# Spline distances folded on ScalarE for tile 1, a plain first copy of the picked queries, and a new order of steps

### What is the reference?

```python
def _b_splines(x, grid):                       # cubic, 8 bases for each of 256 inputs
    x = x[..., None]
    bases = ((x >= grid[:, :-1]) & (x < grid[:, 1:])).astype(x.dtype)
    for k in range(1, SPLINE_ORDER + 1):
        bases = (x - grid[:, :-(k + 1)]) / (grid[:, k:-1] - grid[:, :-(k + 1)]) * bases[..., :-1] + ...
    return bases
...
base = jax.nn.silu(x2) @ base_w.T
spl = _b_splines(x2, grid).reshape(x2.shape[0], -1) @ scaled_sw.reshape(D_MODEL, -1).T
...
def _moa(x, ...):                              # 8 heads, each token uses 2 of them
    gates = _topk_gates(x @ gate_w, KA)
    q = (jnp.einsum('bsd,edh->bseh', x, q_w) + q_b) * HD ** (-0.5)
    k = x @ k_w + k_b
    v = x @ v_w + v_b
    scores = jnp.einsum('bqeh,bkh->beqk', q, k)          # + relative positions
    p = jax.nn.softmax(scores, axis=-1)
    ctx = jnp.einsum('beqk,bkh->bqeh', p, v)
    out = jnp.einsum('bqeh,ehd,bqe->bqd', ctx, o_w, gates)
```

### Which lines change?

In tile 1 the fold of the spline distances moves: ScalarE computes f = |2 - f| and then f = relu(2 - f), in place, where VectorE computed min(4 - f, f). Tile 0 keeps the operation of VectorE. In both tiles ScalarE copies the queries of head 0 into both ranks, and VectorE overwrites them with predicated copies for the other seven heads instead of eight. The steps of PE, DVE and ACT stand in a new order in most stages (the first two memsets of GpSimd are exchanged too). Of the order the diff shows the lines around the spline stage and stage d.

```diff
@@ -92,61 +92,63 @@
 GATE_B, GATE_F = 1, 2
 
 
+FOLD_ON_SCALAR = (1,)
+
+
 ORDER = {
     "PE": """
...
-        c_probs:1/1 c_scores:3/1 c_residual/1 c_values:0/1 c_values:1/1 c_probs:2/1 kan_base/0 c_probs:3/1
...
-        kan_idle:0/0 kan_idle:0/1 kan_idle:1/0 d_turn/0 kan_base/1 d_values_gate/0 d_keys/0 d_query:0/0 d_query:1/0
-        kan_mm:0/1 kan_mm_lower:0/1 kan_mm:1/1 kan_mm_lower:1/1 d_one_hot/0 d_picked/0 kan_idle:1/1 d_turn/1
-        d_rel:0/0 d_rel:1/0 d_values_gate/1 d_query:0/1 d_keys/1 d_query:1/1 d_one_hot/1 d_scores/0 scores_idle:0/0
-        d_columns/0 d_picked/1 d_probs:0/0 d_probs:1/0 d_values:0/0 d_rel:0/1 d_rel:1/1 d_values:1/0 d_columns/1
...
+        c_values:3/0 c_result/0 c_scores:0/1 c_scores:1/1 c_probs:0/1 c_residual/1 kan_turn/0 c_scores:2/1
+        c_probs:1/1 c_scores:3/1 c_values:0/1 c_values:1/1 c_probs:2/1 kan_base/0 c_probs:3/1 c_values:2/1
...
+        kan_idle:0/1 kan_idle:1/0 d_turn/0 kan_base/1 d_keys/0 d_values_gate/0 d_query:0/0 d_query:1/0 d_one_hot/0
+        kan_mm:0/1 kan_mm_lower:0/1 kan_mm:1/1 kan_mm_lower:1/1 d_picked/0 kan_idle:1/1 d_rel:0/0 d_turn/1 d_rel:1/0
+        d_values_gate/1 d_query:0/1 d_keys/1 d_query:1/1 d_one_hot/1 d_scores/0 scores_idle:0/0 d_picked/1
+        d_probs:0/0 d_probs:1/0 d_columns/0 d_values:0/0 d_rel:0/1 d_rel:1/1 d_columns/1 d_values:1/0 heads_idle:0/0
...
     "DVE": """
...
-        d_turn/0 kan_within:0/1 kan_within:1/1 d_values_gate/0 d_best/0 kan_spline:0/1 kan_lower:0/1 kan_spline:1/1
-        kan_lower:1/1 d_one_hot/0 d_pick:0/0 d_pick:1/0 src_stats/1 moa_norm/1 d_turn/1 d_rel/0 d_values_gate/1
-        d_best/1 d_gates/0 d_one_hot/1 d_pick:0/1 d_pick:1/1 d_scores:0/0 d_scores:1/0 d_probs/0 d_factors/0
...
+        kan_silu/1 d_turn/0 d_values_gate/0 d_best/0 d_one_hot/0 kan_spline:0/1 kan_lower:0/1 kan_spline:1/1
+        kan_lower:1/1 d_pick:0/0 d_pick:1/0 src_stats/1 d_gates/0 moa_norm/1 d_turn/1 d_rel/0 src_norm/1
+        d_values_gate/1 d_best/1 d_one_hot/1 d_pick:0/1 d_pick:1/1 d_scores:0/0 d_scores:1/0 d_gates/1 d_probs/0
+        d_factors/0 d_rel/1 src_norm/0 d_spread:0/0 d_spread:1/0 d_heads/0 d_scores:0/1 d_scores:1/1 d_out/0
...
     "ACT": """
...
-        kan_silu/1 kan_distance:0/1 d_turn/0 kan_distance:1/1 kan_squares:0/1 kan_squares:1/1 d_keys/0 d_one_hot/0
-        d_picked/0 d_turn/1 d_gates/0 d_rel/0 d_keys/1 d_one_hot/1 d_columns/0 d_scores:0/0 d_scores:1/0 d_picked/1
...
+        kan_silu/1 kan_distance:0/1 d_turn/0 kan_fold:0/1 kan_squares:0/1 kan_distance:1/1 d_keys/0 kan_fold:1/1
+        kan_squares:1/1 d_pick/0 d_gates/0 d_one_hot/0 d_picked/0 d_turn/1 d_rel/0 d_pick/1 d_keys/1 d_gates/1
+        d_one_hot/1 d_scores:0/0 d_scores:1/0 d_picked/1 d_columns/0 d_probs/0 d_spread:0/0 d_rel/1 d_spread:1/0
...
@@ -221,6 +223,7 @@
         thresholds = sb("thresholds", [P, E0])
         class_bias = sb("class_bias", [P, CLASSES])
         inner_bias = sb("inner_bias", [P, 1])
+        two = sb("two", [P, 1])
 
         def w(name):
             a, n = PACK[name]
@@ -297,6 +300,9 @@
             n = KGROUP * C * P
             a = (4 * q + k) * n
             return ROOM_K[t][:, a:a + n].rearrange("p (b n) -> p b n", b=KGROUP)
+
+        def inner_side(t):
+            return clipped if t in FOLD_ON_SCALAR else within
 
         def late(a, n):
             return [ROOM_K[t][:, a:a + n] for t in range(T)]
@@ -373,6 +379,7 @@
         pv_copied, pv_turned = signal("pv_copied", "ACT", "c_result"), signal("pv_turned", "PE", "c_result")
         tanh_half, silu_ready = signal("tanh_half", "ACT", "kan_silu"), signal("silu_ready", "DVE", "kan_silu")
         distance, within = signal("distance", "ACT", "kan_distance"), signal("within", "DVE", "kan_within")
+        folded, clipped = signal("folded", "ACT", "kan_fold"), signal("clipped", "ACT", "kan_fold")
         squares = signal("squares", "ACT", "kan_squares")
         spline_made, lower_made = signal("spline_made", "DVE", "kan_spline"), signal("lower_made", "DVE", "kan_lower")
         less_made = signal("less_made", "DVE", "spline_less")
@@ -387,6 +394,7 @@
         oht_mm, oht_ready = signal("oht_mm", "PE", "d_one_hot"), signal("oht_ready", "ACT", "d_one_hot")
         dgt_mm, dgt_ready = signal("dgt_mm", "PE", "d_columns"), signal("dgt_ready", "ACT", "d_columns")
         qd_mm, picked = signal("qd_mm", "PE", "d_query"), signal("picked", "DVE", "d_pick")
+        first_pick = signal("first_pick", "ACT", "d_pick")
         qs_mm, qs_ready = signal("qs_mm", "PE", "d_picked"), signal("qs_ready", "ACT", "d_picked")
         rel_mm = signal("rel_mm", "PE", "d_rel")
         rel_low, rel_high = signal("rel_low", "DVE", "d_rel"), signal("rel_high", "ACT", "d_rel")
@@ -1003,11 +1011,23 @@
                                                 bias=class_bias[:, k:k + 1])
                 last.then_inc(distance.sem, 1)
 
+            def kan_fold(t, q):
+                act.wait_ge(*distance.at(t, q + 1))
+                f = spline_buf(t, q, 0)
+                nc.scalar.activation(f, f, ACT.Abs, scale=-1.0, bias=two[:, :]).then_inc(folded.sem, 1)
+                act.wait_ge(*folded.at(t, q + 1))
+                nc.scalar.activation(f, f, ACT.Relu, scale=-1.0, bias=two[:, :]).then_inc(clipped.sem, 1)
+
             def kan_squares(t, q):
-                act.wait_ge(*within.at(t, q + 1))
+                act.wait_ge(*inner_side(t).at(t, q + 1))
                 f = spline_buf(t, q, 0)
                 nc.scalar.activation(spline_buf(t, q, 1), f, ACT.Square, scale=-0.5 ** 0.5, bias=inner_bias[:, :])
                 nc.scalar.activation(spline_buf(t, q, 2), f, ACT.Square, scale=(1 / 6) ** 0.5).then_inc(squares.sem, 1)
+
+            def d_pick(t):
+                act.wait_ge(*qd_mm.at(t, 1))
+                nc.scalar.activation(QS[t], PS[t][:, 0, 0:HD].rearrange("p (a h) -> p a h", a=1).broadcast_to((P, RANKS, HD)),
+                                     ACT.Copy).then_inc(first_pick.sem, 1)
 
             def d_keys(t):
                 act.wait_ge(*kd_mm.at(t, 1))
@@ -1073,9 +1093,9 @@
                 "b_turn": plain_turn(COL_B), "b_spread": b_spread, "up": up,
                 "c_turn": plain_turn(COL_C), "c_query": c_query, "c_scores": c_scores, "c_probs": c_probs, "c_result": c_result,
                 "kan_turn": first_half_turn(COL_KAN, lambda t: XK[t][:, 0:P], "ln_g", "ln_b"),
-                "halve_base": halve_base, "kan_silu": kan_silu, "kan_distance": kan_distance, "kan_squares": kan_squares,
+                "halve_base": halve_base, "kan_silu": kan_silu, "kan_distance": kan_distance, "kan_fold": kan_fold, "kan_squares": kan_squares,
                 "d_turn": first_half_turn(COL_MOA, lambda t: XT[t][:, 0, :], "ln1_w", "ln1_b"),
-                "d_keys": d_keys, "d_gates": d_gates, "d_one_hot": d_one_hot, "d_columns": d_columns, "d_picked": d_picked,
+                "d_pick": d_pick, "d_keys": d_keys, "d_gates": d_gates, "d_one_hot": d_one_hot, "d_columns": d_columns, "d_picked": d_picked,
                 "d_rel": d_rel, "d_scores": d_scores, "d_probs": d_probs, "d_spread": d_spread, "d_heads": d_heads,
                 "f_turn": first_half_turn(COL_FF, lambda t: XT[t][:, 0, :], "ln2_w", "ln2_b"),
                 "f_spread": f_spread, "f_up": f_up})
@@ -1318,7 +1338,7 @@
 
             def kan_spline(t, q):
                 f, inner, outer = (spline_buf(t, q, k) for k in (0, 1, 2))
-                dve.wait_ge(*within.at(t, q + 1))
+                dve.wait_ge(*inner_side(t).at(t, q + 1))
                 dve.wait_ge(*squares.at(t, q + 1))
                 keep(t, v.tensor_tensor(inner, inner, f, ALU.mult))
                 keep(t, v.scalar_tensor_tensor(outer, f, 0.0, outer, ALU.max, ALU.mult))
@@ -1373,7 +1393,9 @@
                 dve.wait_ge(*oh_ready.at(t, 1))
                 if half:
                     dve.wait_ge(*picked.at(t, 1))
-                for h in range(EH):
+                else:
+                    dve.wait_ge(*first_pick.at(t, 1))
+                for h in range(1 - half, EH):
                     e = half * EH + h
                     ins = v.copy_predicated(QS[t], OH[t][:, :, e:e + 1].bitcast(I32).broadcast_to((P, RANKS, HD)),
                                             PS[t][:, half, h * HD:(h + 1) * HD].rearrange("p (a h) -> p a h", a=1)
@@ -1453,6 +1475,7 @@
             for k in range(CLASSES):
                 v.memset(class_bias[:, k:k + 1], 1.5 - k).then_inc(consts_made, 1)
             v.memset(inner_bias[:, :], 2.0 ** 0.5).then_inc(consts_made, 1)
+            v.memset(two[:, :], 2.0).then_inc(consts_made, 1)
 
             def iota():
                 dve.wait_ge(consts_made, CONSTS - 1)
@@ -1480,7 +1503,7 @@
                 "f_columns": gate_columns(GATE_F, EF), "f_bias": f_bias, "f_base": f_base, "f_down": f_down})
 
 
-CONSTS = E0 + T + CLASSES + 1 + 1 + 1
+CONSTS = E0 + T + CLASSES + 1 + 1 + 1 + 1
 
 
 def kernel(**inputs):
```

(67 more changed lines are left out.)

### What did one profiled run look like?

The page is one execution under the profiler, slowest core; times in us unless marked ns, Lnnn a source line. Parts: engine busy times, 40 slices in busy tenths (PEclk is TensorE's granted clock), DMA queues, the critical chain, the costliest instruction groups (busy, mean ns, idle before and its releaser), DMA issues.

```text
span 161.8 us, 2646 instructions; the slowest of 8 cores (159.6 to 161.8 us)
## 1 busy us (share of the span) xinstructions
PE 151.8 (94%) x890; PEld 124.8 (77%) x890; DVE 103.5 (64%) x324; ACT 64.3 (40%) x205; POOL 11.7 (7%) x24
## 2 busy tenths in 40 slices
PE   6899999999999988789999998999999999999991
PEld 6668899979978856347876686668788989998880
DVE  0142666315848676898968986787456575648874
ACT  3014203980645543797039002238146250472020
POOL 8210100001000010100030001000010001000000
PEclk9999999999999999999999999999999999999999
DMA  4999999999470399400000000110300000000001
GB/s 112 267 284 292 203 308 362 339 368 316 182 250 9 71 301 245 165 0 0 6 0 0 0 0 0 65 41 17 95 0 0 6 0 0 0 0 4 0 0 65
DMA packets 6276, 17.69 MB, mean 109 GB/s; under 512 B 724, under 2 KB 2936, under 8 KB 5880
## 3 DMA queue, kind: packets, MB, share of 16 engines
q1 hardware_dynamic: 5544, 16.74, 33.9%
q10 hardware_dynamic: 720, 0.79, 1.6%
HBM read 16.74 MB, written 0.79 MB: 108 GB/s over the span
## 4 chain that ended last, share of the span: by engine, by line
PE 84%; ACT 5%; DVE 4%; DMA 2%; issue 2%; DVEq 1%; POOL 0%; ACTq 0%
PE psum L519 78%; DMA ctx_columns<-in_ctx_t 2%; PE psum L544 2%; PE psum L679 1%; ACT room_late_tile L1051 1%; ACT room_probs_tile L969 1%; PE psum L797 1%; DVE probs_columns_tile L1279 1%; ACT room_late_tile L1002 1%; DVE room_late_tile L1413 1%; ACT probs_columns_tile L977 1%; DVEq L190 0%; PE psum L696 0%; PE psum L778 0%; ACT room_late_tile L1010 0%
## 5 line engine op out<-in xcount | busy, mean ns | idle before, releaser
L519 PE MATMUL psum<-normed_columns_tile,w_slot 128*128 128x128 f32 x256 | 30.9, 276 | 0.0
L519 PEld LDWEIGHTS psum<-normed_columns_tile,w_slot 128*128 128x128 f32 x256 | 30.1, 192 | 0.9 <-issue 0.5
L519 PE MATMUL psum<-w_slot,hidden_columns_tile 128*128 128x256 f32 x128 | 29.7, 381 | 0.3 <-issue 0.2
L519 PEld LDWEIGHTS psum<-w_slot,hidden_columns_tile 128*128 128x128 f32 x128 | 23.5, 190 | 4.5 <-issue 1.7
L947 ACT ACTIVATE hidden_columns_tile<-psum,packed_weights 128x128 f32<-128x128 f32 x64 | 17.9, 378 | 13.2 <-PE psum L519 13.2
L1442 DVE SCALAR_TENSOR_TENSOR residual_rows_tile<-psum,gates_tile,residual_rows_tile 128x256 f32<-128x256 f32 x30 | 13.8, 481 | 2.4 <-PE psum L519 1.8
L498 POOL TENSOR_TENSOR rstd_tile<-rstd_tile,minus_half 128x1 f32<-128x1 f32 (+1 forms) x12 | 6.9, 576 | 109.6 <-DVE rstd_tile L1106 109.6
L519 PE MATMUL psum<-spline_weights,room_late_tile 128*128 128x256 f32 x64 | 14.4, 381 | 0.0
L519 PEld LDWEIGHTS psum<-spline_weights,room_late_tile 128*128 128x128 f32 x64 | 12.0, 190 | 2.2 <-issue 0.6
L519 PE MATMUL psum<-packed_weights,normed_columns_tile 128*128 128x512 f32 (+3 forms) x40 | 10.8, 398 | 0.1
L969 ACT ACTIVATE room_probs_tile<-psum,neg_max_tile 128x256 f32<-128x256 f32 x16 | 7.4, 470 | 5.8 <-DVE neg_max_tile L1272 5.8
(11 more groups left out here) (178 smaller groups left out, 224.8 us busy)
## 6 DMA issues: line engine op xcount, KB each, us to landing
...
```

The source lines that it names most:

```text
L519: return pe.matmul(o, a, b, start=start, stop=stop)
```

### How fast was the old version?

| what | value |
|---|---|
| time, median of 3 runs | 163.07 us |
| the profiled execution: time, its span on the slowest core | 163.49 us, 161.8 us |
| TensorE (PE) busy | 151.8 us, 94% of the span, 890 matmuls |
| VectorE (DVE) busy | 103.5 us, 64% |
| ScalarE (ACT) busy | 64.3 us, 40% |
| granted TensorE clock, slowest core | 0.998 |
| share of PE in the chain that ended last | 84% |
| PE, DVE, ACT busy from 82.00 to 90.30 us | 8.30, 6.79, 5.44 us |
| PE, DVE, ACT busy from 90.30 to 97.50 us | 7.20, 6.69, 0.00 us |
| PE, DVE, ACT busy from 97.50 to 104.00 us | 5.97, 4.38, 1.78 us |
| PE, DVE, ACT busy from 57.00 to 64.00 us | 5.94, 4.99, 3.56 us |
| PE, DVE, ACT busy from 64.00 to 75.00 us | 9.00, 10.21, 8.58 us |

### What did the forecast say?

TensorE was taken to bound the kernel, busy for 94% of the span. Tile 1 ahead by 0.6 us plus 0.2 us in cross attention made 0.8 us, less a little for reordering: 162.4 us, range 161.2 to 163.9 us.

### What happened to the run time?

The kernel now needs 0.77% more time.

The changed kernel takes 164.37 us against 163.07 us before (medians of 7 runs each): 1.30 us slower, ratio 1.0077 with a 95% interval of 1.0053 to 1.0102. The ratio leaves out three runs that were slower as a whole than the others of their kernel: 184.8 us before, 166.58 and 186.51 us changed. The profiled execution is the one of 166.58 us: its core 0 waited 3.6 us for its first weights, had a granted clock of 0.99 as a whole, and started stage b at 22.90 us where the other cores started it at 18.93 to 20.01 us.

The account below looks back on a forecast made before the run.

Parts of the forecast that it names:

- Less a little lost to reordering elsewhere: Stages outside the examined ones: the new order costs a little, taken off the summed gain of 0.8 us.
- The fold chain on ScalarE delays the picks: Spline stage, tile 1: serial ScalarE passes make VectorE finish at 98.7 us instead of 97.85; tile 1's turn about 1 us later.
- Tile 1 gives that back: Tile 1's picking: one copy less (0.5 us), tile 0's gates (0.9 us) out of the way; 0.6 us ahead there.
- The way to 164.3 us that the forecast named: Opposite case: ScalarE's chain makes PE wait 1 us in spline matmuls and delays tile 1's turn beyond its regain; 164.3 us.
- The moved residual turn, "0.2 us": Cross attention: filling PE's waits, 2.9 us idle from 57 to 75 us, with this turn may give 0.2 us.
- That only idle time was to be won or lost: Whole kernel: TensorE is busy 94% and loses no matmul, so only its 10 us of idle time can be won.

### Why was the prediction wrong?

The forecast was 162.4 us, 0.7 us faster, with a range of 161.2 to 163.9; measured were 164.37 us, 1.30 us slower. The main cause of the outcome is the new order in stage b, the mixture of experts of the first block, which the forecast did not examine: it costs 0.75 us. The second is the fold on ScalarE, whose delay the forecast had right in sign and near in size (0.63 us on tile 1), but whose recovery it had wrong (0.06 us where it counted on 1.4 us). Below, a turn is TensorE's transpose of a tile's normed rows at the start of a stage (b, c, d), and the body is the way from tile 0's b turn to the last matmul, taken on the shortest of the 8 cores: 137.50 us before, 138.74 us changed.

**"Less a little lost to reordering elsewhere": the step that failed.** The forecast's sum put some 0.1 us on it and gave no reason. In stage b ScalarE's eight small key copies, 3.80 us in one run, now stand ahead of an expert activation that TensorE's next product waits for, and the gate product that used to lie in between went behind it. TensorE idles 0.84 us, and the stretch from tile 1's b turn to tile 0's c turn grew from 13.87 to 14.62 us. With only that activation put ahead of the copies the stretch took 13.55 us, the body fell from 138.74 to 137.67 us, and the ratio to the kernel before fell from 1.0077 to 1.0029. With that and the fold back on VectorE the body was 137.25 us and the time level with before (ratio 0.9991), so the two together account for the loss. The copies' early place costs nothing when it is the only edit to the kernel before (ratio 0.9981, stretch 13.81 us), so the cause is their place together with the rest of the new order. Which part of the rest is only partly shown. With the gate product put back where it was, the stretch fell to 14.15 us, but the next one grew by 0.38 us, so that 0.09 us of the two was won; VectorE's new order also starts the copies 0.25 us later, and no run takes that back alone.

**The fold chain on ScalarE delays the picks: right in mechanism and near in size.** The forecast had VectorE done with picking tile 0's queries 0.85 us later, measured against tile 0's d turn; it was 0.63 us. It had tile 1's d turn about 1 us later; it was 0.63 us (16.08 for 15.45 us), since VectorE makes its rows ready behind the picks. It had the product of the picked queries 0.4 us later; it was 0.19 us (13.44 and 13.63 us behind the d turn). With the fold back on VectorE the stretch between the two d turns fell to 15.67 us, so 0.41 of the 0.63 us are the fold's; in the order of before, the fold on ScalarE alone made it 16.84 us (ratio 1.0069). The forecast took about 0.65 us for a pass over 128x512; those with a bias tile took 0.71 to 0.72 us and the one without 0.61, and the pass after a hand-off started 0.74 us behind the one before, so a fold cost two pitches of about 0.75 us, 1.5 for the 1.4 forecast. What the Trainium skill states in "ScalarE: Activation LUTs", section "What ACT_TABLE_LOAD costs" (186 ns and 0.833 ns an element, and 93 ns for each pointer operand) gives an estimate of 0.61 and 0.71 us for these passes; the trace agrees. The Trainium skill's table in the same page, section "Rules for kernel authors", lists relu, max and min as work for VectorE, with bf16 rates as the reason; this kernel is float32, and here the fold took 0.69 us as one pass on VectorE and about 1.5 us as two on ScalarE.

**"Tile 1 gives that back": the second step that failed.** The forecast let VectorE's copies for tile 1 start 0.9 us earlier, as tile 0's gates no longer stand in front of them, and end 0.5 us earlier still, and put tile 1 0.6 us ahead. (By its own terms, 0.5 and 0.9 us less the 1 us of the later turn are 0.4 us.) It did not count TensorE's own work there: the copies need the query product, each half of which is four matmuls in 1.88 us. Timeline of the changed kernel, core 6, with tile 1's d turn at 99.87 us:

```profile
100.91 2.42 PE L527 MATMUL psum<-packed_weights,normed_columns_tile 128*128 128x136 f32 x8 [0.16 <-ACT normed_columns_tile L899]
...
103.16 0.61 PE L527 MATMUL psum<-normed_columns_tile,packed_weights 128*128 128x128 f32 x4
...
103.36 0.38 ACT L1029 ACTIVATE room_late_tile<-psum 128x256 f32<-128x256 f32 x1 [2.20 <-PE psum L527]
...
103.61 1.88 PE L527 MATMUL psum<-packed_weights,normed_columns_tile 128*128 128x512 f32 x4
...
103.88 1.40 DVE L1400 COPY_PREDICATED room_late_tile<-one_hot_tile,psum 128x256 f32<-128x256 int32 x3 [1.04 <-ACT room_late_tile L1029]
...
105.53 1.88 DVE L1400 COPY_PREDICATED room_late_tile<-one_hot_tile,psum 128x256 f32<-128x256 int32 x4 [0.25 <-PE psum L527]
...
106.41 1.03 PE L527 MATMUL psum<-ctx_columns,ident 128*128 128x256 f32 x4
...
107.55 0.67 PE L527 MATMUL psum<-zero_padded 128*128 128x256 f32 x2
```

VectorE waits 1.04 us for ScalarE's plain copy of head 0 (0.38 us from 103.36), which itself needs the first half of the query product, so the gates moved out of the way won no earlier start: 4.01 us behind tile 1's d turn, where it was 3.72 us before (104.16 and 100.44 us). Heads 4 to 7 then wait for the second half of the product, which ends 5.62 us behind the turn (5.64 us before); with four copies of 1.88 us behind it, the picks end 7.54 us behind the turn, where they ended 7.60 us before. Shorter work of VectorE ahead of that product had next to nothing to shorten. The product of the picked queries comes at 107.55 us, 0.11 us behind the end of the unread matmuls that fill in for it. Counted from tile 0's d turn it stands at 23.75 us, where it stood at 23.18 us before: 0.57 us behind instead of 0.6 us ahead.

**The way to 164.3 us that the forecast named: its number came near by luck.** It had ScalarE's chain make TensorE wait 1 us in the spline matmuls too, and tile 1's turn delayed by more than its shorter picking regains. The second part came true (0.63 us later, 0.06 us regained). Of the first there is 0.29 us: the 32 spline matmuls of tile 1 took 7.36 us, 7.07 us before and 7.07 us again with the fold back on VectorE. The time came to 164.37 us only with the 0.75 us of stage b, which that way did not contain.

**The moved residual turn, "0.2 us": not seen.** The new order puts it behind TensorE's longest wait in the cross attention, and that wait of 0.98 us is still 0.98 us; the stretch from tile 1's c turn to tile 0's spline turn went from 7.47 to 7.44 us. (The idle time from 57 to 75 us that the forecast took from the table as 2.9 us is 18.00 less 5.94 and 9.00, 3.06 us.)

**That only idle time was to be won or lost: right.** The granted clock was 0.995 to 1.000 on all cores of the two executions but one, whose clock was low only in the opening; no matmul was added or removed (890 in both), and the loss is idle time of TensorE.
